# A fused four-layer block on eight cores: smaller opening arrays, first norm by halves, later queries grouped, gate weights multiplied into the input's, and new instruction orders

## The diff under test

- Opening: `ctx_k` goes through the queue of x and holds the key weights of two head pairs instead of four; the other two come with the first value weights in `kv0`. The first norm runs as two halves, each with its own statistics, root and transpose.
- Queries: a head pair's product takes the first half's 128 tokens only; the second half's queries are made later, four pairs to a bank, and evicted by one VectorE instruction each (`qg`, `qf`).
- Recurrence inputs: the raw centred x is transposed, multiplied by the carried state and by both Wi and Wg*Wi (a product made once on the chip, `wg`); the deviation is transposed into a row (`R1`, `Rc`) and multiplied in afterwards (`sc2`). `Bm` uses 0.5*A + Bm.
- `tp`, `L2`, `G`, `U`, `dn` are cut into pieces of half the size, and all order strings are new. Weight loads of the experts share a semaphore by pairs.

```diff
-warm:0,20 kp:0 kp:1 kp:2 tr0 kp:3 vp:0 qp:0 vp:1 sc:0 qp:1 vp:2 sc:1 qp:2 vp:3 qp:3 sc:2 kp:4 tp:0 qp:4 sc:3 ou:0 kp:5 tp:1 qp:5 sc:4 vp:4 tp:2 kp:6
...
-U:5,0 warm:1,1 st:50 G:6,0 warm:1,1 st:51 U:6,0 T2:1 st:52 warm:1,1 G:7,0 st:53 Th:2,0 lg:1 warm:1,1 st:54 U:7,0 warm:1,1 st:55 Th:3,0 G:8,0 warm:1,1
-st:56 Th:4,0 dn:0,0 st:57 G:0,1 st:58 U:0,1 st:59 G:1,1 Th:5,0 st:60 U:1,1 Th:6,0 st:61 dn:1,0 G:2,1 st:62 dn:2,0 U:2,1 st:63 G:3,1 ro:2 Th:7,0 dn:3,0
-U:3,1 dn:4,0 Th:8,0 T2:2 dn:5,0 Th:0,1 dn:6,0 G:4,1 dn:7,0 G:0,2 lg:2 dn:8,0 U:0,2 Th:1,1 dn:0,1 G:1,2 dn:1,1 Th:2,1 U:1,2 Th:3,1 G:2,2 dn:2,1 U:2,2
...
+warm:0,24 kp:0 warm:0,1 kp:1 warm:0,1 tr0:0 vp:0 warm:0,1 qp:0 kp:2 sc:0 qp:1 tr0:1 kp:3 vp:1 qp:2 sc:1 sc:2 qp:3 vp:2 tp:0,0 kp:4 tp:0,1 vp:3 qp:4
+sc:3 ou:0 kp:5 tp:1,0 vp:4 qp:5 tp:1,1 sc:4 vp:5 tp:2,0 kp:6 tp:2,1 vp:6 qp:6 ou:1 sc:5 tp:3,0 vp:7 tp:3,1 kp:7 sc:6 ou:2 tp:4,0 qp:7 pj:0 tp:4,1 ou:3
...
+st:49 dn:2,0,0 Th:4,0 G:7,0,0 st:50 dn:2,0,1 G:7,0,1 dn:3,0,0 st:51 Th:5,0 U:7,0,0 dn:3,0,1 st:52 U:7,0,1 T2:1 dn:4,0,0 st:53 dn:4,0,1 G:8,0 dn:5,0,0
+st:54 Th:6,0 lg:1 dn:5,0,1 st:55 warm:1,2 G:0,1,0 G:0,1,1 st:56 warm:1,3 dn:6,0,0 U:0,1,0 warm:1,3 st:57 U:0,1,1 warm:1,1 Th:7,0 st:58 G:1,1,0
+dn:6,0,1 st:59 warm:1,1 G:1,1,1 U:1,1,0 Th:8,0 U:1,1,1 warm:1,1 st:60 dn:7,0,0 warm:1,1 G:2,1,0 warm:1,2 st:61 G:2,1,1 dn:7,0,1 st:62 U:2,1,0 dn:8,0
+U:2,1,1 st:63 Th:0,1 G:3,1,0 ro:2 G:3,1,1 dn:0,1,0 U:3,1,0 dn:0,1,1 U:3,1,1 Th:1,1 T2:2 G:4,1 Th:2,1 lg:2 G:0,2,0 G:0,2,1 Th:3,1 U:0,2,0 dn:1,1,0
...
+U:0,2,1 Th:4,1 G:1,2,0 dn:1,1,1 G:1,2,1 U:1,2,0 dn:2,1,0 U:1,2,1 dn:2,1,1 G:2,2,0 dn:3,1,0 G:2,2,1 dn:3,1,1 U:2,2,0 dn:4,1 U:2,2,1 Th:0,2 G:3,2,0
...
+        kv0 = sb("kv0", [P, 6 * P])
...
+                sp.dma_start(ctx_k[:], a["ctx_k"]).then_inc(s_ctx_k, 16)
+                sp.dma_start(kv0[:], a["kv0"]).then_inc(s_kv0, 16)
                 sp.dma_start(q_mk[0][:], a["q_mk0"]).then_inc(s_q_mk[0], 16)
-                sp.dma_start(v_w[0][:], a["v0"]).then_inc(s_v_w[0], 16)
                 sp.dma_start(q_mk[1][:], a["q_mk1"]).then_inc(s_q_mk[1], 16)
+                sp.dma_start(mv[:, MVCUTS[0]], a["mv"][:, MVCUTS[0]]).then_inc(s_mv[0], 16)
...
-                def inputs(h):
-                    nc.scalar.activation(inp[:, h, :], B_FB[h][:, 0:TH], ACT.Identity,
-                                         bias=cols[:, COL_BI:COL_BI + 1]).wait_op(s_pi[h], 1, GE).then_inc(s_inp[h], 1)
+                def deviation_row(h):
+                    nc.scalar.copy(dev_row[:, h, :], B_FA[h][:, 3 * TH:4 * TH]).wait_op(s_tr2[h], 1, GE).then_inc(s_row[h], 1)
...
+                def gate_weights(n):
+
+                    if n == 0:
+                        nc.vector.tensor_copy(gate_in[:], B_KQ[:, 0:P]).wait_op(s_wgp, 1, GE).then_inc(s_wge, 1)
+                    else:
+                        dve.wait_ge(s_qcols, 2)
+                        nc.vector.scalar_tensor_tensor(out=half_bg[:], in0=B_KQ[:, P:P + 1], scalar=0.5, in1=half_bg[:], op0=ALU.mult,
+                                                       op1=ALU.add).wait_op(s_wgp, 1, GE).then_inc(s_wge, 1)
+
+                def second_queries(g):
+                    js = slice(HP // 2 * g, HP // 2 * g + HP // 2)
+                    nc.vector.scalar_tensor_tensor(out=q_t[:, js, TH:T], in0=B_KQ[:].rearrange("p (j t) -> p j t", t=TH), scalar=-0.125,
+                                                   in1=neg_q[:, js].unsqueeze(2).to_broadcast([P, HP // 2, TH]), op0=ALU.mult,
+                                                   op1=ALU.add).wait_op(s_qg, g + 1, GE).then_inc(s_qf, 1)
...
-                    nc.vector.scalar_tensor_tensor(out=retained[:].rearrange("p (s b) -> p s b", b=B), in0=B_FA[h][:, 0:TH].rearrange("p (s b) -> p s b", b=B), scalar=-0.5,
-                                                   in1=carried[:].rearrange("p (b s) -> p s b", s=S)[:, SH * h:SH * h + SH, :],
-                                                   op0=ALU.mult, op1=ALU.mult).wait_op(s_t1[h], 1, GE).then_inc(s_ret[h], 1)
+                    nc.vector.tensor_tensor(retained[:].rearrange("p (s b) -> p s b", b=B), B_FA[h][:, 0:TH].rearrange("p (s b) -> p s b", b=B),
+                                            carried[:].rearrange("p (b s) -> p s b", s=S)[:, SH * h:SH * h + SH, :],
+                                            ALU.mult).wait_op(s_t1[h], 1, GE).then_inc(s_ret[h], 1)
+
+                def scale_inputs(h):
+
+                    nc.vector.scalar_tensor_tensor(out=scaled[:, h], in0=B_FA[h][:, TH:3 * TH].rearrange("p (n t) -> p n t", t=TH), scalar=-0.5,
+                                                   in1=dev_row[:, h, :].unsqueeze(1).to_broadcast([P, 2, TH]), op0=ALU.mult,
+                                                   op1=ALU.mult).wait_op(s_row[h], 1, GE).then_inc(s_sc2[h], 1)
 
                 def drives(h):
-                    nc.vector.scalar_tensor_tensor(out=drive[:, h, :], in0=gate_of(h), scalar=-1.0, in1=inp[:, h, :], op0=ALU.add,
-                                                   op1=ALU.mult).wait_op(s_gate[h], 1, GE).then_inc(s_u[h], 1)
+                    nc.vector.scalar_tensor_tensor(out=drive[:, h, :], in0=scaled[:, h, 0, :], scalar=cols[:, COL_BI:COL_BI + 1], in1=gate_of(h),
+                                                   op0=ALU.add, op1=ALU.mult).wait_op(s_gate[h], 1, GE).then_inc(s_u[h], 1)
...
-                    nc.tensor.matmul(B_KQ[:, T:2 * T], wq_of(j), xt0[:], start=True,
+                    nc.tensor.matmul(B_KQ[:, T:T + TH], wq_of(j), xt0[:, 0:TH], start=True,
                                      stop=True).wait_op(s_q_mk[part_of(j)], 16, GE).then_inc(s_qp, 1)
+
+                def second_queries(g):
+                    if g == 0:
+                        pe.wait_ge(s_xnt, NH)
+                        pe.wait_ge(s_kd, HP)
+                        pe.wait_ge(s_qd, HP)
+                    else:
+                        pe.wait_ge(s_wge, 2)
+                    for n in range(HP // 2):
+                        mm = nc.tensor.matmul(B_KQ[:, TH * n:TH * n + TH], wq_of(HP // 2 * g + n), xt0[:, TH:T], start=True, stop=True)
+                    mm.then_inc(s_qg, 1)
+
+                def gate_weights():
+
+                    pe.wait_ge(s_qf, 1)
+                    nc.tensor.matmul(B_KQ[:, 0:P], l1_w[:, WI_ROWS, :], l1_w[:, WG, :], start=True, stop=True).wait_op(s_l1w, 16, GE)
+                    nc.tensor.matmul(B_KQ[:, P:P + 1], l1_w[:, WG, :], cols[:, COL_BI:COL_BI + 1], start=True, stop=True).then_inc(s_wgp, 1)
...
+                def expert_products(n, c, m, i, dst):
+
+                    cs = slice(P * i, P * i + P)
                     if m == 0:
-                        return nc.tensor.matmul(dst, x_f[:, 0, :], expert[:, n, CW * c:CW * c + CW], start=True, stop=True)
+                        return nc.tensor.matmul(dst[:, cs], x_f[:, 0, :], expert[:, n, CW * c + cs.start:CW * c + cs.stop], start=True, stop=True)
...
                 def project_in(h):
-                    pe.wait_ge(s_l1w, 16)
-                    nc.tensor.matmul(B_FB[h][:, 0:TH], l1_w[:, WI, :], retained[:], start=True, stop=True).wait_op(s_ret[h], 1, GE).then_inc(s_pi[h], 1)
+
+                    if h == 0:
+                        pe.wait_ge(s_wge, 2)
+                    for n, w in enumerate((l1_w[:, WI, :], gate_in[:])):
+                        mm = nc.tensor.matmul(B_FA[h][:, TH * (1 + n):TH * (2 + n)], w, retained[:], start=True, stop=True).wait_op(s_ret[h], 1, GE)
+
+                def deviation_row(h):
+                    nc.tensor.transpose(B_FA[h][:, 3 * TH:4 * TH], rstd[:, h:h + 1].to_broadcast([P, P]),
+                                        ident[:]).wait_op(s_nw[h], NEWTON * own_norm(2, h) + 2, GE).then_inc(s_tr2[h], 1)
 
                 def drive_inputs(h):
-                    nc.tensor.matmul(B_Z[h][:, 0:TH], l1_w[:, WB, :], inp[:, h, :], start=True, stop=False).wait_op(s_inp[h], 1, GE)
-
-                def project_gate(h):
-                    nc.tensor.matmul(B_FA[h][:, 0:TH], l1_w[:, WG, :], inp[:, h, :], start=True, stop=True).wait_op(s_inp[h], 1, GE).then_inc(s_pg[h], 1)
+
+                    pe.wait_ge(s_ha, 3)
+                    pe.wait_ge(s_inp[h], 1)
+                    nc.tensor.matmul(B_Z[h][:, 0:TH], mid_a[:], inp[:, h, :], start=True, stop=False).wait_op(s_u[h], 1, GE)
...
-                    for i in range(TPC):
-                        for half in range(1 if m == 0 else 2):
-                            rows = slice(QT * half, QT * half + QT) if m else slice(0, P)
-                            t = TPC * (2 * c + half if m else c) + i
-                            mm = nc.tensor.matmul(B_DN[rows, 0:D], h_t[:, k % BUF, P * i + rows.start:P * i + rows.stop], expert[:, 2, P * t:P * t + P],
-                                                  start=c == 0 and i == 0, stop=half == 1 and c == CHUNKS[m] - 2 and i == TPC - 1).wait_op(s_hc, k + 1, GE)
-                    mm.then_inc(s_dn, 1)
+                    if m == 0 and c % 4 == 0 and i == 0:
```

(103 more changed lines are left out.)

211 lines of the change are left out of this document (108 added, 103 removed).

## What the kernel has to compute

```python
x = x + tanh(g_xattn[0]) * attention(layernorm(x), ctx, ctx)       # 16 heads of 64, 64 own keys + 128 memory keys
x = x + tanh(g_ffn[0])   * sign_ffn(layernorm(x))                  # 128(+/-) -> 512 -> 512 -> 128, weights +-1, relu
x = x + tanh(g_xattn[1]) * recurrence(layernorm(x), ctx, ctx)
x = x + tanh(g_ffn[1])   * experts(layernorm(x))                   # 32 experts, 8 chosen in 4 of 8 groups, + a shared one

def step(carry, xs):                                               # the recurrence: 64 steps, one after the other
    r, state = carry
    qt, kt, vt = xs
    r = decay * r + kt * vt
    retained = (qt * r).reshape(B, D)
    inp = retained @ Wi.T + bi
    gate = sigmoid(inp @ Wg.T + bg)
    blended = gate * state + (1.0 - gate) * inp
    state = tanh(blended @ A.T + inp @ Bm.T)
    return (r, state), state @ Wo.T + bo
```

## Baseline

| | |
|---|---|
| time, median of 3 runs | 138.03 us (137.92 to 138.53) |
| the profiled execution: its own time, and its span | 137.94 us, span 136.4 us |
| granted TensorE clock, both dies | 1.000 |
| busy share of the span: TensorE, VectorE, ScalarE, GpSimd | 93%, 56%, 46%, 31% |
| `warm` transposes (L784) | x111, 23.3 us busy |
| step products (L947) on TensorE | x126, 22.0 us busy |
| down products (L1038) | x96, 10.3 us busy, mean 282 ns |
| expert gate and up products: L972 (part 0), L975 (parts 1, 2) | x32, mean 419 ns; x64, mean 401 ns |
| loads: x, ctx_k | 128.0 KB, 4.9 us to landing; 397.5 KB, 5.3 us |
| chain that ended last | TensorE 82%, VectorE 4%, issue 4%, DMA 4% |

### Profiler output for the unedited kernel

One profiled execution on the slowest core, in us unless ns is written; L12 is line 12 of the kernel. 1 busy time (PEld: TensorE's weight loads), 2 busy tenths in 40 slices (PEclk: granted clock), 3 DMA queues, 4 the chain that ended last, 5 costly groups with the idle time before them and its releaser, 6 DMA issues.

```text
span 136.4 us, 4124 instructions; the slowest of 8 cores (134.0 to 136.4 us)
## 1 busy us (share of the span) xinstructions
PE 127.2 (93%) x1477; PEld 100.8 (74%) x1477; DVE 76.2 (56%) x308; ACT 62.9 (46%) x224; POOL 42.3 (31%) x74
## 2 busy tenths in 40 slices
PE   4969879999989988999999999999999999999992
PEld 4837557678877966888889988888777766856661
DVE  3276464766637068575251163477568863768532
ACT  4044766787926425764332424234354544424350
POOL 2050333786963414363010020101333312221310
PEclk9999999999999999999999999999999999999999
DMA  2998960722502429420000001000000000000000
GB/s 50 213 336 268 252 195 9 109 42 60 180 5 82 148 53 169 170 82 0 5 0 2 5 2 38 0 0 5 0 0 0 5 2 0 0 0 24 0 10 12
DMA packets 5043, 8.64 MB, mean 63 GB/s; under 512 B 736, under 2 KB 1824, under 8 KB 5024
## 3 DMA queue, kind: packets, MB, share of 16 engines
q1 hardware_dynamic: 4880, 7.98, 22.5%
q10 hardware_dynamic: 144, 0.41, 1.0%
HBM read 8.12 MB, written 0.13 MB: 61 GB/s over the span
## 4 chain that ended last, share of the span: by engine, by line
PE 82%; DVE 4%; issue 4%; DMA 4%; ACT 2%; POOL 2%; DVEq 0%; POOLq 0%; ACTq 0%
PE bank L947 10%; PE bank L784 8%; PE score L975 7%; PE score L972 6%; PE bank L1038 6%; PE bank L849 5%; PE bank L865 4%; PE score L837 4%; PE bank L880 4%; PE score L1011 4%; PE bank L914 4%; DMA x_tok<-in_x 4%; PE bank L808 3%; PE bank L870 3%; PE bank L817 3%
## 5 line engine op out<-in xcount | busy, mean ns | idle before, releaser
L370 POOL TENSOR_TENSOR prob<-prob,inv_sum 128x256 f32<-128x256 f32 x32 | 19.0, 615 | 22.4 <-DVE inv_sum L585 22.4
L784 PE MATMUL bank<-ident 128*128 128x128 f32 x111 | 23.3, 306 | 1.8 <-POOL ident L422 1.8
L947 PEld LDWEIGHTS bank<-gated,half_a 128*128 128x128 f32 x126 | 18.8, 188 | 7.1 <-DVE gated L682 4.9
L484 ACT ACTIVATE state<-bank 128x4 f32<-128x4 f32 x64 | 11.0, 172 | 24.5 <-PE bank L947 24.1
L947 PE MATMUL bank<-gated,half_a 128*128 128x4 f32 x126 | 22.0, 245 | 0.0
L682 DVE SCALAR_TENSOR_TENSOR gated<-bank,state 128x4 f32<-128x4 f32 x63 | 10.1, 161 | 20.3 <-ACT state L484 18.9
L784 PEld LDWEIGHTS bank<-ident 128*128 128x128 f32 x111 | 16.9, 172 | 2.2 <-issue 1.9
L416 POOL TENSOR_TENSOR hid<-gu,chosen 128x256 f32<-128x256 f32 x16 | 9.9, 617 | 27.6 <-DVE gu L751 16.9
L447 ACT ACTIVATE prob<-score,row_min 128x256 f32<-128x256 f32 x32 | 15.0, 473 | 2.5 <-PE bank L849 2.4
L365 POOL TENSOR_TENSOR rstd<-mean_var,minus_half 128x1 f32<-128x1 f32 (+1 forms) x8 | 4.6, 572 | 35.8 <-DVE mean_var L548 35.8
L590 DVE COPY pt<-bank 128x512 f32<-128x512 f32 x16 | 11.0, 690 | 5.2 <-PE bank L849 4.8
(11 more groups left out here) (136 smaller groups left out, 222.2 us busy)
## 6 DMA issues: line engine op xcount, KB each, us to landing
expert<-in_gate_w SPq DMA_DIRECT2D x4, 256.0 KB, 3.9
expert<-in_up_w SPq DMA_DIRECT2D x4, 256.0 KB, 4.4
expert<-in_down_w SPq DMA_DIRECT2D x4, 256.0 KB, 3.5
q_mk<-in_q_mk SPq DMA_DIRECT2D x2, 256.0 KB, 6.7
v_w<-in_v SPq DMA_DIRECT2D x2, 256.0 KB, 7.6
mv<-in_mv SPq DMA_DIRECT2D x2, 256.0 KB, 6.9
q_mk<-in_q_mk SPq DMA_DIRECT2D x1, 512.0 KB, 9.1
v_w<-in_v SPq DMA_DIRECT2D x1, 512.0 KB, 9.6
```

Source lines behind the costliest of these rows:

```text
L370: nc.gpsimd.tensor_tensor(pb, pb, inv_sum[:, i % 2, e:e + 1].to_broadcast([P, KW]), ALU.mult).wait_op(s_inv, i + 1, GE).then_inc(s_pn, 1)
L484: nc.scalar.activation(of_step(state[:, h, :], t), of_step(B_Z[h][:, 0:TH], t), ACT.Tanh).wait_op(s_z, t + 1, GE).then_inc(s_st, 1)
L784: nc.tensor.transpose(B_WARM[part][:, 0:P], ident[:], ident[:])
L947: nc.tensor.matmul(of_step(B_Z[t // SH][:, 0:TH], t), half_a[:, 0, :], gated[:, (t - 1) % 2, :], start=False, stop=True, skip_group_check= ...
```

## Timing with the edit

The edit cost 0.53% of the run time.

| | before | after |
|---|---|---|
| time, median of 18 runs | 137.90 us (137.39 to 140.21) | 138.49 us (138.01 to 139.76) |
| ratio after / before | | 1.0053, 95% interval 1.0029 to 1.0078 |
| the profiled execution: its own time, its span | 137.94, 136.4 us | 138.47, 136.9 us |
| spans of the eight cores | 134.0 to 136.4 us | 134.4 to 136.9 us |

What follows compares the result with a forecast made beforehand. TensorE's order was taken to set the end: full from about 12 us, paced by the recurrence from step 12, then an expert tail. 138.0 - 2.6 - 0.7 - 0.4 - 0.3 = 134.0 us, between 132.0 and 136.9.

Steps and rivals of the forecast that it cites:

- halves let the first scores start perhaps 0.7 us earlier: Opening, where TensorE waits 1.11 us for the normalised x: a norm in halves starts the first scores earlier, 0.7 us gained.
- The tail: Expert work behind step 63: part 0 moves ahead, output to last logits falls from 5.3 to about 2.7 us, 2.6 gained.
- I keep 0.94 us a step: no gain, no loss: Steps 36 to 63: work moving in replaces warm transposes and fits in finer pieces, so the pace stays at 0.94 us.
- The finer sign layers: Between steps 12 and 36 of the recurrence: finer sign-layer pieces gain 0.3 us.
- The recurrence's inputs: Inputs lose about three hops, but attention still fills TensorE there, so only 0.4 us is counted.
- strongest way to a slower end: Split products reload weights, packed steps stretch to 1.05 us, giving back 3 us; routing keeps the tail long: 139.5 us; slower 0.06.

## Review

### Why the prediction was wrong

The forecast was 134.0 us (132.0 to 136.9), a gain of 2.9%; measured were 138.49 us, 0.5% slower than before (ratio 1.0053, 1.0029 to 1.0078).

**The main cause.** TensorE stops in the middle of the attention work, with nothing to wait for, until a DMA transfer of the queue "instruction" has come, which I read as the next block of its own program. Before, two cores stopped there for 0.78 us; with the change all eight stop for 1.8 to 2.6 us, and on three of them the clock then runs at 1.2 GHz for about 3 us. Two things moved towards each other. The changed opening brings the first score product 2.3 us earlier (12.21 to 9.92 us on the slowest cores), so TensorE reaches the end of what it holds at 16.8 instead of 19.9 us. And the weight loads are issued earlier, as the scores release them, and `l1_w` besides waits for the second score group instead of the fifth (12.77 against 23.13 us), so that the DMA engines are full from 16 to 18 us. With nothing changed but when the weight loads are issued, the same kernel took 135.54 us, a ratio to the kernel before of 0.9822 (0.9779 to 0.9865), and no core stopped for over 0.8 us: the stops and the clock are worth about 3 us. In the kernel before, loads issued early alone made stops at the same place (0.2 to 2.7 us on all cores) and 1.1% more time. Why exactly a block comes late stays open: see the last section.

**The step that failed** is that what the opening gains moves everything behind it ("halves let the first scores start perhaps 0.7 us earlier", added to the sum). The scores did start earlier, by 2.3 us on the slowest cores and 1.7 by the median of the eight, so the term was even too small. But the sum had no term for the stretch from there to step 1 of the recurrence, which grew from 44.05 to 49.10 us. Of the 5.05 us, 1.84 are the longer stop (2.62 against 0.78). About 1.6 are the clock: of two pairs of cores with equal stops (2.35 and 2.08 us), the one that lost the clock needed 1.65 and 1.58 us more in this stretch. The other 1.6 or so fit attention work that the new order puts ahead of step 1 instead of behind it (`tp:12`, `sc:14`, `ou:11`); with the loads re-timed, four cores without any stop took 44.6 to 45.0 us here, against 43.1 to 43.7 on the six without one before. Most of it comes back, as steps 1 to 12 fell from 11.54 to 10.38 us.

**The tail was right in size.** Down chunks of expert part 0 and transposes were to leave the tail, for 2.6 us. Six down chunks and two transposes moved ahead of step 63, and the recurrence's output to the last logits was forecast at 2.7 us and took 2.79; from step 63 to the end it fell by 2.75 us, against the 2.6 forecast. That it came out so close is in part luck: no gate product crosses step 63 the other way, for which 0.5 us were taken off. And in the stretch from the output to the last logits the small shared chunk, which was counted in, had stood behind it already, `G:0,2` left it too, and half of `G:3,1` and the whole of `dn:0,1` came in, none of which was counted.

**"I keep 0.94 us a step: no gain, no loss" was wrong.** The recurrence's steps 35 to 63 grew from 26.22 to 27.86 us, in every run with the new order. The prediction's reason was that the work that moves in replaces warm transposes. It does so between steps 35 and 55, where these transposes, which compute nothing, fall from 22 to 5 and the time grows by only 0.27 us. Between steps 55 and 63 the time grows by 1.36 us, and there the new order has 14 warm transposes where the old one has one. Counted from start to start, they hold TensorE for 2.14 us, against 0.11; the gate and up products take 0.63 us more, and the other work there 1.3 us less. Step 56 of the changed kernel, core 4, takes 1.67 us (109.26 to 110.93), six warm transposes (L818) in it, against 0.90 to 0.95 before:

```profile
108.67 0.66 PE L1035 MATMUL score<-expert,x_f 128*64 128x128 f32 x8
109.26 0.39 PE L1006 MATMUL bank<-gated,half_a 128*128 128x4 f32 x2
109.50 0.52 PE L818 MATMUL bank<-ident 128*128 128x128 f32 x3
109.86 0.39 PE L1100 MATMUL bank<-expert,h_t 128*128 128x128 f32 x2
110.18 0.44 PE L1035 MATMUL score<-expert,x_f 128*64 128x128 f32 x4
110.55 0.55 PE L818 MATMUL bank<-ident 128*128 128x128 f32 x3
110.93 0.28 PE L1006 MATMUL bank<-gated,half_a 128*128 128x4 f32 x2
```

No run took these transposes out, so how much of their time a step could really save is not shown. The smaller part is the split products of part 1. A whole product before (core 1, L975), and behind step 63 halves between halves of down products after (core 4, L1035); two halves in a row and a half alone stand in the rows above (108.67 and 110.18):

```profile
107.34 0.65 PE L975 MATMUL score<-expert,x_f 128*64 128x256 f32 x4
107.93 0.39 PE L947 MATMUL bank<-gated,half_a 128*128 128x4 f32 x2
```

```profile
119.19 0.39 PE L1035 MATMUL score<-expert,x_f 128*64 128x128 f32 x4
119.41 0.39 PE L1100 MATMUL bank<-expert,h_t 128*64 128x128 f32 x4
119.62 0.39 PE L1035 MATMUL score<-expert,x_f 128*64 128x128 f32 x4
```

A whole product holds TensorE for 0.59 us from start to start, and so do two halves in a row (108.67 to 109.26). A half that stands alone, with a product of another tile shape (`128*128`) behind it, takes 0.37 (110.18 to 110.55), so two such take 0.74; with half a down product of its own shape (`128*64`) behind it, it takes 0.22 (119.19 to 119.41). So it isn't the halving that costs here but what stands behind the half, about 0.15 us each time, and the new order has more lone halves between the steps. With the orders behind step 31 as before, the halves stood together, the warm transposes stood as before, and steps 35 to 63 took 26.3 us. That stretch gave back 1.6 us of the tail's gain, and it is most of what parts 135.54 us, with the stops gone, from the 134.0 of the forecast.

**The finer sign layers** were worth more than the 0.3 us put on them: steps 12 to 31 fell from 17.56 to 16.96 us, by 0.91 in the steps 12 to 24 where these layers lie, with 0.31 given back behind them. It is hidden because steps 31 to 35, where the new order brings the first part's output, transpose and logits one step and its first gate product two steps earlier, grew from 3.28 to 3.89 us (3.74 on some cores); with the old orders behind step 31 they took 3.28 again. **The recurrence's inputs** (0.4 us) were not tried by themselves, nor was how much of the 2.3 us of the opening is the smaller arrays and how much the halved norm.

**The prediction's strongest way to a slower end** was stretched steps and a routing chain that keeps the tail long. The steps did stretch, by half of what was feared (1.6 against 3 us), but the tail got shorter, and what made the kernel slower stood in neither.

### What to carry to other kernels

A wait of "issue" in the middle of a run of matmuls, at the same record on every core, was here the program itself arriving late: look for the instruction queue's transfer near it and for what fills the DMA engines at that time. An opening that gets faster can run into this, so move bulk loads out of the stretches in which a block is due, and check the next block and the one after, as a load moved away from one stop made another three times here. Compare the cores: where only some have the stop, their spans give its price without any further run. And before counting work as moved into warm transposes, count these in each stretch of the new order: here the last eight steps got thirteen more.

### What the runs showed of the hardware

- TensorE stopped after the same number of matmul records (200 in the new kernel, 201 in the old) on every core that stopped there, and went on 1.2 to 1.7 us after the end of a transfer of the instruction queue. With the DMA share at 0.98 to 1.05 from 16 to 18 us the stop was 1.8 to 2.6 us; in the four runs in which the transfer began at 12.2 to 15.8 us it was 0.98 us at most.
- A stop costs more than itself where the clock falls behind it: about 3 us at 1.2 GHz, some 1.6 us of time. Over the eight profiles no stop up to 1.64 us was followed by it, of those from 1.76 to 2.70 us some were (one of 1.76 and two of three of 2.35, but not the one of 2.70), and all from 2.79 us on; behind 3.29 and 4.80 us the clock stayed low for about 7 us. So the length of the stop alone doesn't decide it.
- The lateness isn't bandwidth alone: with the loads spread and `v2` later, the third block's transfer began at 23.1 us on core 1 and at 28.8 on core 0, under the same issues 0.55 us apart, and core 0's DMA share was 0.13 in the 2 us before. What decides it was not settled.
- A 128-column half of a 64-column-tile product held TensorE for 0.22 to 0.27 us in the ten places with half a down product of the same tile shape (`128*64`) behind it, and for 0.32 to 0.37 us in most places with a `128*128` product behind it.
